# Filling the query and key stacks of the first attention by transfers within SBUF

## The edit

The copy of `plain` to memory and the three reads of 256 KB from it are gone. In their place each head and each of the three copies has a transfer of 32 rows of 2 KB within SBUF, twelve for the queries and twelve for the keys of a batch. ScalarE now waits for the stack of the batch before, and no longer for the copy to memory, before it overwrites `plain`.

```diff
-        moved = {w: dram(w + "0_moved", (BATCH, P, 2, SEQ)) for w in "qk"}
...
-        moved_out = {w: sem(f"moved_out_{w}0") for w in "qk"}
...
             def move(w, b, stacked_after):
                 freed(eng, (w, b, 0))
-                eng.dma_start(moved[w][b], plain[w][:].bitcast(F32)).then_inc(moved_out[w], 16)
                 if stacked_after:
                     eng.wait_ge(s_done, stacked_after)
-                eng.wait_ge(moved_out[w], 16 * (b + 1))
                 for n, s_ in enumerate(STACK[w]):
-                    eng.dma_start(stack[w][n * HD:(n + 1) * HD, b % 3].bitcast(F32),
-                                  moved[w][b][:, s_, :].rearrange("(j d) n -> d j n", d=HD)).then_inc(stack_in[w][b], 16)
+                    for j in range(HPG):
+                        eng.dma_start(stack[w][n * HD:(n + 1) * HD, b % 3, j].bitcast(F32),
+                                      plain[w][j * HD:(j + 1) * HD, s_, :].bitcast(F32)).then_inc(stack_in[w][b], 16)
...
                     if b:
-                        eng.wait_ge(moved_out[w], 16 * b)
+                        eng.wait_ge(stack_in[w][b - 1], 48 * HPG)
                     nc.scalar.activation(plain[w][:, 0, :], bank((w, b, 0)), ACT.Copy,
                                          scale=SCALE if w == "q" else 1.0).then_inc(qh_done, 1)
...
                         for w in "qk":
-                            eng.wait_ge(stack_in[w][s // HPG], 48)
+                            eng.wait_ge(stack_in[w][s // HPG], 48 * HPG)
```

## The computation

```python
B, T, C = x.shape            # 4, 512, 512
q = (x @ Wq + bq).reshape(B, T, N_Q, d).transpose(0, 2, 1, 3)
k = (x @ Wk + bk).reshape(B, T, N_KV, d).transpose(0, 2, 1, 3)
v = (x @ Wv + bv).reshape(B, T, N_KV, d).transpose(0, 2, 1, 3)
q = _rope(q)
k = _rope(k)
qg = q.reshape(B, N_KV, g, T, d)
scores = jnp.einsum('bhgnd,bhsd->bhns', qg, k) * (1.0 / jnp.sqrt(jnp.float32(d)))
mask = jnp.tril(jnp.ones((T, T), dtype=bool))
att = jax.nn.softmax(jnp.where(mask, scores, -jnp.inf), axis=-1)
```

## Baseline

| | |
|---|---|
| median of three runs | 1722.17 us (1722.0 to 1726.39) |
| profiled execution, its own time | 1724.3 us |
| its span | 1722.6 us |
| granted TensorE clock, mean of the span | 0.946 of full speed |
| TensorE matmul busy | 1510.0 us (88%) |
| VectorE, ScalarE busy | 959.3 us (56%), 761.9 us (44%) |
| front stage, 0 to 330 us: TensorE busy | 203.99 us |
| 50 to 72 us: TensorE busy, DMA share, clock | 14.82 us, 0.74, 0.81 |
| 93 to 115 us: TensorE busy, DMA share, clock | 7.25 us, 0.72, 0.66 |

### Profiler output for the unedited kernel

How to read it: one execution, slowest core, us unless ns; L and a number is a source line. 1 busy time by engine, 2 the same in 40 slices (tenths; PEclk the granted TensorE clock), 3 DMA queues, 4 the chain that set the end, 5 groups by cost and what they waited for, 6 DMA issues and landing times.

```text
span 1722.6 us, 26138 instructions
## 1 busy us (share of the span) xinstructions
PE 1510.0 (88%) x9429; PEld 1323.7 (77%) x9429; DVE 959.3 (56%) x1306; ACT 761.9 (44%) x1283; POOL 310.5 (18%) x330
## 2 busy tenths in 40 slices
PE   5647384999999999999999959898799999999996
PEld 5645263999999999999999847676687887878875
DVE  6426263676657665666566446552355565565563
ACT  3335152444444444444444354453355464464462
POOL 7422502743454310000000042101000000000000
PEclk8868695999999999999999989999999999999999
DMA  8742625666766766566656264342434353442521
GB/s 283 234 136 62 114 76 165 208 220 220 242 232 202 237 219 213 194 226 219 213 193 227 86 215 151 138 168 87 122 99 134 107 141 97 134 146 74 147 74 37
DMA packets 176239, 279.57 MB, mean 162 GB/s; under 512 B 11793, under 2 KB 103473, under 8 KB 174130
## 3 DMA queue, kind: packets, MB, share of 16 engines
q1 hardware_dynamic: 162290, 244.11, 44.9%
q0 software_dynamic: 8448, 24.19, 4.1%
q10 hardware_dynamic: 5440, 10.49, 1.6%
HBM read 218.41 MB, written 60.33 MB: 162 GB/s over the span
## 4 chain that ended last, share of the span: by engine, by line
PE 60%; DMA 13%; DVE 10%; ACT 9%; issue 4%; SPq 1%; POOL 1%; ACTq 0%; DVEq 0%; POOLq 0%
PE up L1321 25%; PE y_ps L1338 12%; PE pj_l L1864 10%; PE o_ps_l L1916 4%; ACT p_l L1984 3%; DMA x<-r_d 2%; DMA r_d<-res_l 2%; PE mlp_ps L1624 2%; PE t_ps_l L1900 2%; ACT pt_hi_l L1992 2%; PE hid_ps L1608 2%; DVE pt_lo_l L2080 2%; DMA abs_raw<-in_L_ffn_w_fc 1%; DVE w_lo L1266 1%; DVE nmax_l L2072 1%
## 5 line engine op out<-in xcount | busy, mean ns | idle before, releaser
L1321 PE MATMUL up<-xs_hi,w_hi 128*128 128x256 f32 x1280 | 359.3, 281 | 3.8 <-DVE xs_lo L1270 2.5
L1321 PE MATMUL up<-xs_lo,w_hi 128*128 128x256 f32 x1280 | 358.5, 280 | 0.0
L1321 PE MATMUL up<-xs_hi,w_lo 128*128 128x256 f32 x1280 | 358.2, 280 | 0.0
L1266 DVE TENSOR_TENSOR w_lo<-w_raw,w_hi 128x3072 fp32r<-128x3072 f32 x80 | 272.5, 3408 | 115.2 <-ACT w_hi L1219 114.4
L1321 PEld LDWEIGHTS up<-xs_hi,w_hi 128*128 128x128 f32 x1280 | 241.7, 189 | 10.8 <-DVE w_lo L1266 3.8
L1321 PEld LDWEIGHTS up<-xs_lo,w_hi 128*128 128x128 f32 x1280 | 241.6, 189 | 2.7
L1321 PEld LDWEIGHTS up<-xs_hi,w_lo 128*128 128x128 f32 x1280 | 241.7, 189 | 0.0
L1219 ACT CAST w_hi<-w_raw 128x3072 fp32r<-128x3072 f32 x80 | 221.4, 2769 | 33.4 <-SPq L105 15.4
L1984 ACT ACTIVATE p_l<-s_ps_l,nmax_l 128x512 f32<-128x512 f32 (+3 forms) x256 | 131.4, 525 | 143.5 <-DVE nmax_l L2072 143.5
L2080 DVE TENSOR_TENSOR pt_lo_l<-t_ps_l,pt_hi_l 128x1280 fp32r<-128x1280 f32 x64 | 95.5, 1492 | 129.4 <-ACT pt_hi_l L1992 129.4
L1233 ACT ACTIVATE silu<-up 128x512 f32<-128x512 f32 x80 | 48.0, 601 | 226.6 <-PE up L1321 226.6
(11 more groups left out here) (287 smaller groups left out, 3108.8 us busy)
## 6 DMA issues: line engine op xcount, KB each, us to landing
w_raw<-in_L_ffn_w SPq DMA_DIRECT2D x240, 512.0 KB, 4.7
q_stack_l<-q_moved_l SPq DMA_DIRECT2D x48, 256.0 KB, 4.3
k_stack_l<-k_moved_l SPq DMA_DIRECT2D x48, 256.0 KB, 4.2
y_d<-y_rows ACTq DMA_DIRECT2D x20, 512.0 KB, 3.4
q_moved_l<-q_hi_lo_l SPq DMA_DIRECT2D x16, 512.0 KB, 2.7
k_moved_l<-k_hi_lo_l SPq DMA_DIRECT2D x16, 512.0 KB, 3.4
xin<-in_L_attn_x SPq DMA_DIRECT2D x4, 1024.0 KB, 7.4
xn_d<-xin SPq DMA_DIRECT2D x4, 1024.0 KB, 6.3
```

The source lines that it names most:

```text
L1266: eng.tensor_tensor(wlo[:, s, :], raw[:, r, :], whi[:, s, :].bitcast(F32), ALU.subtract).then_inc(wlo_done, 1)
L1321: last = eng.matmul(up_ps[q][n][:, j * SLOTS:(j + 1) * SLOTS], w[:, s, at], v[:, k, :], start=(step == 0), stop=(step == 3 * KC - 1))
```

## On the chip

The kernel needs nearly the same time, 0.46% more.

| | before | after |
|---|---|---|
| median of five runs each | 1723.12 us | 1731.84 us |
| lowest to highest | 1722.0 to 1726.91 | 1729.12 to 1734.5 |
| span of the profiled execution | 1722.6 us | 1732.2 us |
| the lead ends (ScalarE goes to the router) | 114.85 us | 118.96 us |
| first matmul of the experts | 295.9 us | 302.0 us |

The change made the kernel slower: a ratio of 1.0046 with a 95% interval from 1.0027 to 1.0065, taken over all runs. The two medians lie 8.7 us apart.

A forecast was written before the change was run, and what follows sets the result against it. It took SyncE's queue to bound the lead: 1.1 to 1.8 us saved per batch plus 0.5 to 1 us from the load, about 3 x 2 = 6 us; 1722.2 - 5.7 = 1716.5 us, 8 in 10 between 1708 and 1730 us.

The forecast's parts named there:

- What bounds the lead: In the lead's batches 0 to 2, SyncE's queue and not an engine sets the time, through the load of abs_raw.
- What is removed: In each batch, the waits for the copies of queries and keys go: 4.27 + 5.64 = 9.91 us.
- What an issue costs: On SyncE's queue, 24 issues at 0.45 us each take about 10.8 us, turning 12.58 us into 10.8 to 11.5 us.
- What the load behind gains: The load of abs_raw behind the moves, 6.14 us, shortens by 0.5 to 1 us a batch.
- What comes later: Batch 3's moves, during the attention, bring nothing; everything after the lead shifts by the same 5.7 us.
- The other side: 32-row transfers cost 0.7 us each on the DMA engines, 24 take 16.8 us, about 1735 us; over 0.3% slower: 0.22.

## Looking back

### Why the prediction was wrong

**What bounds the lead: right.** The prediction said that SyncE's queue sets the length of a batch of the lead, by way of the load of the absolute-value part that stands behind the moves, and not an engine. With nothing changed but the place of this load, ahead of the key moves, the changed kernel fell from 1731.84 to 1712.11 us. The kernel before gained by the same edit too, from 1723.67 to 1714.27 us, so the order is worth something with either form. With 8 issues a batch in place of 24, for the same bytes within SBUF (and with other rows in the stacks), the changed kernel took 1706.66 us, where the kernel before took 1723.79 us beside it; then the queue no longer sets the first two batches, whose chain of waits goes over the engines, most of it on TensorE's projections.

**What is removed: right.** Both waits for copies left the path, together 9.91 us in the first batch. The prediction did not take them for a gain by themselves but set the added issues against them.

**What an issue costs: the step that failed.** The prediction took 0.45 us for each of the 24 issues, from reads of memory and a small load from memory, and got 10.8 to 11.5 us for the stretch from the first query issue to the load. Neither of those is a transfer with both ends in SBUF. Such a one holds the queue for 0.63 us: twelve took 7.59 us. The same twelve transfers of 32 rows read from memory took 5.44 us, and transfers within SBUF of 96 rows each 0.62 to 0.65 us in most groups. The difference is there with no issue just ahead: the first issue of a group, made when the queue had been waiting, took 0.51 to 0.52 us within SBUF and 0.30 to 0.35 us from memory. So the extra 0.17 to 0.18 us belongs to the issue with both ends in SBUF, whatever its size. The stretch became 15.23 us where it had been 12.58 us, and 24 x (0.63 - 0.45) = 4.3 us a batch is the gap to the forecast of 10.8 us. This is the main cause of the outcome: the 24 issues held the queue 2.65, 3.03 and 2.62 us longer than the copies and large reads in the three batches, together 8.3 us. (The sum of the prediction is loose besides: it gives about 6 us for three batches and takes off 5.7 us, and no term stands behind the upper end of its 10.8 to 11.5 us.)

**What the load behind gains: right in direction, too small.** The forecast was 0.5 to 1 us less than 6.14 us, for large reads that no longer stand ahead and for 1 MB a batch less to move. The load took 5.17 us, and 4.77 and 4.64 us in the next batches where it had been 5.94 and 6.19 us: 0.97, 1.17 and 1.55 us less. That is 3.7 us of the 8.3 us back. 8.3 - 3.7 = 4.6 us, and the lead, which this time began its moves 0.5 us earlier, ended 4.1 us later. Fewer bytes are not needed for the shorter load: with the copy to memory kept and each large read split into four of 64 KB, it took 4.74, 4.34 and 4.64 us.

**What comes later: the moves of the last batch off the path, the rest not fully seen.** The prediction put the last batch's moves, which lie in the attention, at nothing, and had everything after the lead shift by the same amount. Those moves hold the queue from 143.20 to 158.28 us, and the chain of waits goes by the compute engines meanwhile. But the lead ended 4.1 us later, the experts began 6.1 us later, and the rest of the 9.6 us between the two spans lies from the experts on. No trace ties this to the change: over all seven kernels (before, after and the five that were tried), the way from the end of the lead to the first matmul of the experts took 178.1 to 183.0 us, and the way from there to the end 1423.6 to 1430.2 us, with code of the same shape behind the lead. The changed kernel had the longest of both (before: 181.1 and 1426.7 us). With its load moved ahead of the key transfers and the same 24 transfers for the last batch, it took 179.8 us and 1428.8 us. So 4.1 us are traced to the queue, and some 4.6 us of the 8.7 us between the medians stay without a cause shown; the interval, 1.0027 to 1.0065, is 4.7 to 11.2 us.

**The other side was named for a wrong reason.** The prediction gave as its strongest way to a slower kernel, at about 1735 us, a fixed cost of 0.7 us of each small transfer on the DMA engines. The size came near (0.63 us), the place did not: the DMA share fell to 0.47 to 0.56, the transfers landed 2.0 to 2.2 us after their issue with several in flight, and a transfer with three times the rows came at the same step. It was the issuing queue. The Trainium skill, page "DMA: Bandwidth & Descriptors", section "Issuing engines are not separate DMA queues", says that the time to initiate a transfer is usually small relative to the transfer itself. For one transfer the trace agrees (0.63 us against 2.0 us to the landing); but in-order issues add up and overlapped landings don't, and here the sum set the time.

**What the forecast did not see: waits for a copy depend on what stands ahead of it.** The keys' copy took 5.3 to 5.6 us behind three large reads, 2.8 to 2.9 us behind small transfers, and 7.3 to 7.6 us behind a load of 640 KB. With the queries alone within SBUF, the kernel took 1721.1 us, where the kernel before took 1723.67 us, no difference clear of noise: the queries' dearer issues (7.64 against 5.63 us) were paid back by the keys' shorter wait. Only with the keys converted too did the loss appear.

### What to carry to other kernels

Price a transfer that is split into many by the time that its issues hold an in-order queue, and take that price from a row with the same ends, since here one within SBUF cost 0.63 us to issue and one from or to memory 0.42 to 0.46 us. Then ask what stands behind them in that queue: moving each batch's load ahead of twelve issues ended the lead 15.9 us earlier and gave 19.7 us in all, while removing two waits of together 9.91 us a batch for 16 more issues ended the lead 4.1 us later and lost 8.7 us in all. A wait for the landing of a copy is not a property of the copy; change what precedes it, and price it anew.

### What the runs showed of the hardware that was not expected

- An issue on SyncE with both ends in SBUF holds its queue 0.63 us, for 32 rows of 2 KB and, within 0.02 us in most groups, for 96; one from memory 0.46 us for 32 rows of 2 KB. The issue that follows one within SBUF also shows 0.58 us in the timeline, where it otherwise shows 0.37 to 0.43 us.
- Transfers of 64 KB in a row landed after 2.0 to 2.2 us within SBUF and 1.9 us from memory. The Trainium skill, page "DMA: Bandwidth & Descriptors", section "Anatomy of one DMA — SWDGE (gpsimd) path", gives a fixed part of about 2.0 us, mostly completion, for transfers issued by GpSimd. The landings here, issued by SyncE, come near it as a whole; how they divide is not shown. They were overlapped.
- Half of the change gave 0.9995 (0.9982 to 1.0008) of the time before and all of it 1.0046 (1.0027 to 1.0065), so that the effect of both sides is not twice that of one.
